# A mixer-and-MLP block on one core: time-mix one tile further ahead, attention output after all gate pieces

## The chip, the cores and the metric

The kernel runs on one core of a Trainium2 chip. Its time is the device time of one execution in microseconds. The median of three runs is 2456.21 us (2453.73 to 2457.01).

## What is computed

Eight sequences of 1024 tokens with 512 channels go through one block: an RWKV time-mix with adaptive layer norm, and a gated MLP (hidden size 1408) whose activations and weights are rounded to FP4 in blocks of 16.

```python
sa, ca, ga, sb, cb, gb = modulation(c, wmod)          # per sequence; ga, gb kept at least 0.25 in size
h = layernorm(x) * (1 + ca) + sa
x = x + ga * time_mix(h)                              # below
h = layernorm(x) * (1 + cb) + sb
x = x + gb * (Q(silu(Q(h) @ Q(w_gate).T) * (Q(h) @ Q(w_up).T)) @ Q(w_down).T)

def time_mix(x):                                      # shifted = x one token earlier
    k, v, r = (x * m + shifted * (1 - m)) @ W.T  for each of key, value, receptance; r = sigmoid(r)
    out_t = (num + exp(tf + k_t) * v_t) / (den + exp(tf + k_t))        # scan over the tokens
    num, den = td * num + exp(k_t) * v_t, td * den + exp(k_t)
    return (r * out) @ Wo.T + bo

def Q(x):                                             # blocks of 16 along the last axis
    scale = max(max|x| / 6, 1e-12);  return fp4_grid(x / scale) * scale
```

## The kernel before

The 64 tiles are of 128 tokens each, eight to a sequence. After a first block that prepares the weights (some 180 us), five engines run a software pipeline: each has a function `step(g)` that lists, in a fixed order written out by hand, its share of the work of several tiles at once. `each_step` (L301) calls it for the tiles ahead of a hardware loop, in the loop (`Fori`, seven rounds of eight steps), and for the tiles behind it. Between the engines only semaphores count: `nth(engine, sem, tile, k)` is the value that the k-th signal for a tile brings.

Every matrix operand is held as a high and a low part of 16 bits, so each product is three matmuls per 128 rows of the contraction. In a step for tile g the kernel before does:

- TensorE (PE, L1153): gate and up product of g in four pieces (`gate_and_up`, L1140; piece i uses two of four banks, and pieces 2 and 3 reuse those of 0 and 1, so they wait for silu and gated product of piece i-2); between pieces 1 and 2 the projection Wo of tile g+1 (`project`, L1126); then the k, v, r products of tile g+3 (L1172 to 1192), the transposes of the normalised input of tile g+5 (L1197), and the down product of g in two parts (`down`, L1205), each of which waits for its half of `h2T`. Projection and down product share the bank `ps_o`.
- VectorE (DVE, L965): `fin` (down result of g-1 times its gate), the gated products (`gated`), statistics of the input of g+5, the token mix of g+4, and three FP4 roundings. A rounding is `quantise` with passes k = 1 to 8: block maximum, scale, reciprocal, product (4), then, once ACT has squared the row, two roundings (5, 6) and, once POOL has the scale's two parts, the high and low result (7, 8). `q0` and `q1` round the halves of the hidden row of g, `qx` the normalised row `hx` of g+1. In between stand the attention output of g+1 (eviction into `tq` L1006, add to `x2` L1013, statistics L1017), `x2 += fin` for g-1 (L1032), and the wkv of g+3: product, four scans, quotient with a reciprocal (L1105) of 3.35 us.
- ScalarE (ACT, L908): silu of the four pieces (L901), the squares (L365), the casts of the mixed input (L894), exp and tanh of k and r, layer norm's scale and shift (L255, and L933 into `hx`), and 24 activations that make the two shares of the mixed input from the transposes (L287).
- GpSimd (POOL, L817): low parts of the mixed input (L814), low part of the wkv output (L838), the scales' parts (`scale_parts`, L370 to 374), the norm factors (`norm_factors`, L388 to 393), the affine of `hx` (L856, L858), the wkv carry (L871, L831), and the bias add `x2 += tab[0]` for g+2 (L879), which waits until the DVE's reciprocal is next.
- SyncE (SP, L754): input and residual loads, the per-sequence table `tab`, the DMA transposes of `h2l` into `h2T` (L779, two for each half) and of `hxl` into `xT` (L800), and the store of the finished tile (L785).

Of the kernel before, what the change touches and what calls it, by code (L numbers as in the profile page):

```python
# [29 lines left out]
def rwkv_swiglu_kernel(nc, x, time_decay, time_first, share_k, share_v, share_r, wk, wv, wr, wo, bo,  # L30
# [11 lines left out]
    with ctx:  # L42
# [3 lines left out]
        def sem(name):  # L46
# [105 lines left out]
        dn_t, fin_v = sem("dn_t"), sem("fin_v")  # L152

        PER = {ln1_v: 2, ln1_p: 4, ln1_s: 1, ln1_t: 1, hT_s: 25, mix_v: 1, kinh_s: 3, kinl_p: 3,
               kvr_t: 3, exp_s: 2, cin_p: 2, cout_p: 2, wkv_v: 12, rwh_s: 1, rwl_p: 1,
               o_t: 1, o_v: 4, o_p: 4, o_s: 1, aff_p: 2, bias_p: 1, xq_v: 8, xq_s: 1, xq_p: 3, xt_in: 16,
               gu_t: 4, sg_s: 4, h2_v: 4, hq_v: 16, hq_s: 2, hq_p: 6, ht_in[0]: 32, ht_in[1]: 32, dn_t: 1, fin_v: 2}
# [227 lines left out]
        def norm_factors(eng, st, s, done):  # L386

            nc.gpsimd.tensor_scalar(st[:, 8:9], st[:, 7:8], EPS, None, ALU.add).then_inc(s, 1)  # L388
            nc.gpsimd.tensor_scalar(st[:, 10:11], st[:, 6:7], -1.0, None, ALU.mult).then_inc(s, 1)
            eng.wait_ge(s, reg(eng, done(1)))  # L390
            nc.gpsimd.tensor_tensor(st[:, 9:10], st[:, 8:9], mhalf[:, :], ALU.pow).then_inc(s, 1)  # L391
            eng.wait_ge(s, reg(eng, done(3)))
            nc.gpsimd.tensor_tensor(st[:, 11:12], st[:, 9:10], st[:, 10:11], ALU.mult).then_inc(s, 1)
# [356 lines left out]
        with nc.Block() as block:  # L750

            @block.sync
            def _(sp):
                def step(g):  # L754
                    t, j = g
                    n, m, o = later(g, 6), later(g, 2), later(g, -1)
                    if runs(n):
                        ln1_load(sp, n)
                    if runs(m):

                        if past(later(m, -4)):
                            sp.wait_ge(stored[m[1] % 4], came(sp, later(m, -4), 4))
                        sp.dma_start(x2[:, m[1] % 4, :], tile_of(xt, m)).then_inc(xr_in[m[1] % 4], 16)
                    if runs(g) and j % SEQ == 0:

                        if past(o):
                            sp.wait_ge(fin_v, nth(sp, fin_v, o, 1))
# [17 lines left out]
                    n = later(g, 1)  # L786
                    if runs(later(g, 2)) and (j + 2) % SEQ == 0:

                        if past(n):
                            sp.wait_ge(o_v, nth(sp, o_v, n, 1))  # L790
                            sp.wait_ge(aff_p, nth(sp, aff_p, n))
                        sp.dma_start(tab[:, 0:4, :], mod_of(t + (j + 2) // SEQ)[:, 0:4, :].to_broadcast([P, 4, H])
                                     ).then_inc(tab_in, 16)
# [14 lines left out]
            def _(pool):  # L808
# [8 lines left out]
                def step(g):  # L817
                    t, j = g
                    p = later(g, 3)
                    if runs(p):  # L820

                        oc = 2 * (p[1] % 2)
                        if past(later(p, -1)):
                            pool.wait_ge(wkv_v, nth(pool, wkv_v, later(p, -1), 9))
                        if past(later(p, -1)):
                            pool.wait_ge(cout_p, nth(pool, cout_p, later(p, -1)))
                        for n, s in enumerate((num, den)):
                            if p[1] % SEQ < 2:
                                nc.gpsimd.memset(s[:, :, 0:1], 0.0).then_inc(cin_p, 1)
                            else:  # L830
                                nc.gpsimd.tensor_copy(s[:, :, 0:1], carry[:, n, oc:oc + 2].unsqueeze(2)).then_inc(cin_p, 1)  # L831
                    p = later(g, 2)
                    if runs(p):

                        cp, oc = (p[1] // 2) % 2, 2 * (p[1] % 2)

                        pool.wait_ge(rwh_s, nth(pool, rwh_s, p))
                        nc.gpsimd.tensor_tensor(rw[:, cp, 1, oc:oc + 2, :], th[:, :, :], rw[:, cp, 0, oc:oc + 2, :],  # L838
                                                ALU.subtract).then_inc(rwl_p, 1)
# [405 lines left out]
```

## Time and profile before

| | before |
|---|---|
| median of three runs | 2456.21 us |
| the profiled execution | 2449.58 us, span 2447.4 us |
| busy share of the span | PE 89%, DVE 87%, ACT 55%, POOL 54% |
| mean granted clock of TensorE | 0.962 |
| one round of the loop (8 tiles) | 276.24 us |

The page's busy shares are means over the whole span; the preparation ahead of the pipeline is in them. The table of stretches gives them for one round of the loop, where each engine repeats the same eight steps. The views of waits, lines and instructions in order of time tell which engine stood idle in front of which instruction and what released it.

### The profile page before, as it was taken

The page shows a single profiled execution, that of the slowest core. Times are in us where ns is not written, and L with a number is a line of the kernel's source. Part 1 is how long each engine was busy: PE and PEld are TensorE (multiplying, and loading weights), DVE is VectorE, ACT ScalarE, POOL GpSimd, SP SyncE. Part 2 cuts the span into 40 slices and gives each one's busy share as a digit, 9 for nine tenths or more (in the row PEclk, how much of TensorE's full clock was granted, in tenths as well). Part 3 has the DMA queues.
Part 4 walks back from the last instruction along what each step waited for, and adds up shares of the span by engine and source line. Part 5 has one row for each costly group of instructions (what it writes and reads, how often), then busy time and mean ns, then how long its engine had stood idle before and what let it go on. Part 6 is the DMA issues. An engine that isn't in the chain of part 4 may idle for free.

```text
span 2447.4 us, 51506 instructions
## 1 busy us (share of the span) xinstructions
PE 2178.6 (89%) x14272; PEld 1400.7 (57%) x14272; DVE 2139.9 (87%) x3368; ACT 1343.4 (55%) x2792; POOL 1317.4 (54%) x1936
## 2 busy tenths in 40 slices
PE   4425999999999999999999999999999999999987
PEld 1314556665566656665566656665666656666653
DVE  7965999898989989898999989898989989899975
ACT  3455655555655655555555655565555655565421
POOL 6724555565455555665456545655556545655431
PEclk9657999999999999999999999999999999999999
DMA  5400222222222222222222222222222222221221
GB/s 168 161 9 35 49 53 59 68 53 50 59 59 63 57 50 59 63 57 51 59 56 61 61 53 59 63 57 51 59 57 60 61 53 59 63 58 45 50 46 41
DMA packets 302451, 146.84 MB, mean 60 GB/s; under 512 B 266929, under 2 KB 266929, under 8 KB 301113
## 3 DMA queue, kind: packets, MB, share of 16 engines
q1 hardware_dynamic: 295200, 143.01, 24.1%
q8 instruction: 126, 2.06, 0.3%
q10 hardware_dynamic: 6944, 0.29, 0.2%
q14 instruction: 181, 1.47, 0.2%
HBM read 63.47 MB, written 16.86 MB: 33 GB/s over the span
## 4 chain that ended last, share of the span: by engine, by line
DVE 26%; PE 19%; POOL 18%; issue 18%; ACT 6%; DMA 3%; DVEq 1%; POOLq 1%; SPq 1%; ACTq 0%
PE bank L1122 13%; POOL mixed L814 5%; PE bank L1210 4%; DVE nq L355 4%; DVE tq L353 4%; DVE mixed L1076 3%; POOL hx L858 3%; POOL hx L856 3%; DMA h2T<-h2l 3%; ACT hx L933 2%; ACT mixed L894 2%; POOL st L391 2%; DVE amax L345 2%; PE bank L1136 2%; DVE h2l L360 2%
## 5 line engine op out<-in xcount | busy, mean ns | idle before, releaser
L1122 PE MATMUL bank<-w_gu,xT 128*128 128x352 f16 x6144 | 939.2, 313 | 12.3 <-DMA xT<-hxl 11.7
L1122 PEld LDWEIGHTS bank<-w_gu,xT 128*128 128x128 f16 x6144 | 600.4, 98 | 349.6 <-issue 13.0
L1210 PE MATMUL bank<-w_dn,h2T 128*128 128x512 f16 x2112 | 496.5, 390 | 109.9 <-DMA h2T<-h2l 109.9
L1122 PE MATMUL bank<-mixed,w_pr 128*128 128x256 f16 x4608 | 515.8, 273 | 12.6 <-POOL mixed L814 12.4
L1122 PEld LDWEIGHTS bank<-mixed,w_pr 128*128 128x128 f16 x4608 | 451.8, 98 | 71.7 <-ACT mixed L894 12.8
L1210 PEld LDWEIGHTS bank<-w_dn,h2T 128*128 128x128 f16 x2112 | 205.8, 100 | 376.5 <-DMA h2T<-h2l 135.3
L901 ACT ACTIVATE sg<-bank 128x352 f32<-128x352 f32 x256 | 118.5, 463 | 447.7 <-PE bank L1122 447.4
L287 ACT ACTIVATE mixed<-bank,a_now 128x128 f32<-128x128 f32 x768 | 278.5, 555 | 0.0
L287 ACT ACTIVATE before<-bank,a_before 128x128 f32<-128x128 f32 x768 | 273.6, 477 | 1.4 <-PE bank L264 1.3
L871 POOL COPY carry<-num 128x2 f32<-128x2 f32 x64 | 19.0, 298 | 424.9 <-DVE den L1093 424.9
L814 POOL TENSOR_TENSOR mixed<-mixed 128x512 f16<-128x512 f32 x192 | 235.5, 1256 | 11.0 <-ACT mixed L894 11.0
L1105 DVE RECIPROCAL ek<-ek 128x512 f32<-128x512 f32 x64 | 214.6, 3353 | 2.2
L838 POOL TENSOR_TENSOR rw<-th,rw 128x512 f16<-128x512 f32 x64 | 76.6, 1197 | 225.9 <-ACT rw L919 225.9
L370 POOL TENSOR_SCALAR sneg<-amax 128x44 f32<-128x44 f32 (+1 forms) x222 | 148.2, 667 | 89.4 <-DVE amax L345 70.6
L1136 PE MATMUL bank<-w_pr,rw 128*128 128x512 f16 x768 | 177.8, 381 | 15.5 <-POOL rw L838 13.6
L365 ACT ACTIVATE sq<-h 128x704 bf16<-128x704 f32 (+1 forms) x143 | 111.3, 779 | 143.7 <-DVE h L351 143.7
L388 POOL TENSOR_SCALAR st<-st 128x1 f32<-128x1 f32 x128 | 131.2, 1025 | 79.3 <-DVE st L384 73.7
L1070 DVE SCALAR_TENSOR_TENSOR h<-bank,sg 128x352 f32<-128x352 f32 x256 | 132.5, 518 | 33.7 <-ACT sg L901 33.4
L353 DVE SCALAR_TENSOR_TENSOR tq<-sq,h 128x704 f32<-128x704 bf16 (+1 forms) x143 | 125.3, 876 | 17.3 <-ACT sq L365 14.9
L894 ACT CAST mixed<-mixed 128x512 f16<-128x512 f32 x192 | 106.0, 615 | 60.5 <-DVE mixed L1076 60.5
L951 ACT ACTIVATE th<-bank 128x512 f32<-128x512 f32 x64 | 38.2, 597 | 172.2 <-PE bank L1122 172.2
L1136 PEld LDWEIGHTS bank<-w_pr,rw 128*128 128x128 f16 x768 | 74.0, 98 | 101.4 <-issue 18.6
(118 smaller groups left out, 3157.8 us busy)
## 6 DMA issues: line engine op xcount, KB each, us to landing
xa<-in_L_attn_x_dram SPq DMA_DIRECT2D x64, 256.0 KB, 2.7
x<-in_L_attn_x_dram SPq DMA_DIRECT2D x64, 256.0 KB, 2.7
out_dram<-x SPq DMA_DIRECT2D x64, 256.0 KB, 2.1
tab<-mod_dram SPq DMA_DIRECT2D x8, 1024.0 KB, 4.8
h2T<-h2l SPq DMA_TRANSPOSE x256, 2.7
x<-in_L_wmod_dram SPq DMA_DIRECT2D x3, 1024.0 KB, 5.1
mixed<-in_L_wmod_dram SPq DMA_DIRECT2D x3, 1024.0 KB, 6.2
mixed<-in_L_ffn_w_down_dram SPq DMA_DIRECT2D x4, 704.0 KB, 6.0
```

The costliest lines, as they stand in the source:

```text
L287: nc.scalar.activation(dst[:, m, k, :], ps_t[:, k * P:(k + 1) * P], ACT.Identity, scale=table[:, m, 0, k, at_seq(seq)], bias=table[:, m, 1 ...
L353: ins = nc.vector.scalar_tensor_tensor(tmp, sq[:, 0:n], C0, src, ALU.add, ALU.add)
L370: nc.gpsimd.tensor_scalar(n_, amax[:, slot, 0:nb], -factor / 6.0, -factor * TINY, ALU.mult, ALU.min).then_inc(s, 1)
L388: nc.gpsimd.tensor_scalar(st[:, 8:9], st[:, 7:8], EPS, None, ALU.add).then_inc(s, 1)
L814: nc.gpsimd.tensor_tensor(kin[:, m, 1, :, at:at + P], now[:, m], kin[:, m, 0, :, at:at + P], ALU.subtract).then_inc(kinl_p, 1)
L894: nc.scalar.copy(kin[:, m, 0, :, at:at + P], now[:, m]).then_inc(kinh_s, 1)
L901: nc.scalar.activation(sg[:, i % 2, :], bank[2 * (i % 2)][:, 0:PIECE], ACT.Silu, scale=1.0 / (SQ * SW)).then_inc(sg_s, 1)
L1070: nc.vector.scalar_tensor_tensor(h2[:, half, at:at + PIECE], bank[2 * (i % 2) + 1][:, 0:PIECE], 1.0 / (SQ * SW), sg[:, i % 2, :], ALU.mult ...
L1105: nc.vector.reciprocal(ek[:, :, :], ek[:, :, :]).then_inc(wkv_v, 1)
L1122: last = nc.tensor.matmul(out, left[k][a], right[k][b], start=(k == 0 and i == 0), stop=(k == n - 1 and i == 2))
L1136: last = nc.tensor.matmul(ps_o[:, :], rw[:, cp, a, k, at:at + P], w_pr[:, 3, b, k, :], start=(k == 0 and i == 0), stop=(k == KC - 1 and i ...
L1210: last = nc.tensor.matmul(ps_o[:, :], h2T[:, a, k, :], w_dn[:, b, k, :], start=(k == 0 and i == 0), stop=(k == IC - 1 and i == 2))
```

## The change

Two things move. The time-mix of a tile runs one step earlier with respect to its MLP: in step g the input load, statistics, norm and transposes are those of g+6, mix and casts those of g+5, k/v/r, exp, tanh and wkv those of g+4, the wkv output's parts those of g+3, and projection, attention output, norm and affine those of g+2. The rounding `qx` stays with g+1, so `hx` of a tile is finished a step before it is rounded.

Within the step the projection follows all four gate pieces; on the DVE the first half of `qx` comes after `q0`'s pass 4 and `q1` runs without it, the attention output is evicted in `q1` (into the buffer of `ekv`) and added after `q1`, ahead of the second half of `qx`. `x2 += fin` goes from the DVE to POOL, and with the bias add to a place between the row's and `q1`'s scales; POOL's affine takes the bias add's place under the reciprocal. On ACT the normalise into `hx` stands between the two dozens of share activations, and squares, exp and tanh change places. `norm_factors` loses the separate negate. In the hunks below n, n2, p3, p4, n5, q are the tiles g+1, g+2, g+3, g+4, g+5, g+6 and o is g-1, except on TensorE. New orders in a step: ACT: silu 0, cast of the wkv output, silu 1, casts of the mixed input, silu 2, square 0, `ln1_normal`, square of `hx`, silu 3, square 1, exp, tanh, `ln1_last`, `ln1_before`, normalise into `hx`, `ln1_now`. DVE: `fin`, gated 0, statistics of the input, mix, gated 1, q0's 1 to 4, qx's 1 to 4, q0's 5 and 6, gated 2, q0's 7 and 8, gated 3, q1's 1 to 4, eviction, q1's 5 to 8, add and statistics, qx's 5 to 8, wkv. On SP the table load moves to the head of the step, and the store waits for POOL's add.

```diff
         def norm_factors(eng, st, s, done):
             nc.gpsimd.tensor_scalar(st[:, 8:9], st[:, 7:8], EPS, None, ALU.add).then_inc(s, 1)
-            nc.gpsimd.tensor_scalar(st[:, 10:11], st[:, 6:7], -1.0, None, ALU.mult).then_inc(s, 1)
...
-            nc.gpsimd.tensor_tensor(st[:, 11:12], st[:, 9:10], st[:, 10:11], ALU.mult).then_inc(s, 1)
+            nc.gpsimd.tensor_scalar(st[:, 11:12], st[:, 6:7], st[:, 9:10], -1.0, ALU.mult, ALU.mult).then_inc(s, 1)
...
-            for j in range(-4, FIRST):
+            for j in range(-5, FIRST):
                 step((0, j))
...
@@ SyncE, step @@
+                    if runs(n2) and (j + 2) % SEQ == 0:
+                        if past(n):
+                            sp.wait_ge(o_v, nth(sp, o_v, n, 1))
+                            sp.wait_ge(bias_p, nth(sp, bias_p, n))
+                            sp.wait_ge(aff_p, nth(sp, aff_p, n))
+                        sp.dma_start(tab[:, 0:4, :], mod_of(t + (j + 2) // SEQ)[:, 0:4, :].to_broadcast([P, 4, H])
+                                     ).then_inc(tab_in, 16)
...
                     transposes(0, 0, 5)
                     if runs(o):
-                        sp.wait_ge(fin_v, nth(sp, fin_v, o))
+                        sp.wait_ge(fin_p, nth(sp, fin_p, o))
                         sp.dma_start(tile_of(ot, o), x2[:, o[1] % 4, :]).then_inc(stored[o[1] % 4], 16)
...
@@ GpSimd, step, behind the scales of q0 @@
+                    if runs(n):
+                        pool.wait_ge(xq_v, nth(pool, xq_v, n, 1))
+                        scale_parts(pool, NB, 2, SQ, xq_p, lambda k: count(xq_p, n, k))
+                    if runs(n2):
+                        if runs(g):
+                            pool.wait_ge(hq_v, nth(pool, hq_v, g, 8))
+                        pool.wait_ge(xr_in[n2[1] % 4], came(pool, n2, 4))
+                        pool.wait_ge(tab_in, reg(pool, (t + (n2[1] // SEQ + 1)) * 16))
+                        nc.gpsimd.tensor_tensor(x2[:, n2[1] % 4, :], x2[:, n2[1] % 4, :], tab[:, 0, :], ALU.add).then_inc(bias_p, 1)
+                    if runs(o):
+                        pool.wait_ge(fin_v, nth(pool, fin_v, o))
+                        nc.gpsimd.tensor_tensor(x2[:, o[1] % 4, :], fin[:, :], x2[:, o[1] % 4, :], ALU.add).then_inc(fin_p, 1)
                     if runs(g):
                         pool.wait_ge(hq_v, nth(pool, hq_v, g, 9))
                         scale_parts(pool, NBH, 1, SQ, hq_p, lambda k: count(hq_p, g, 3 + k))
...
+                        norm_factors(pool, st2, o_p, lambda k: count(o_p, n2, k))
...
+                        if runs(p4):
+                            pool.wait_ge(wkv_v, nth(pool, wkv_v, p4, 9))
+                        pool.wait_ge(o_s, nth(pool, o_s, n2))
+                        nc.gpsimd.tensor_tensor(hx[:, :], hx[:, :], tab[:, 2, :], ALU.mult).then_inc(aff_p, 1)
...
@@ ScalarE, step, behind ln1_before @@
+                    if runs(n2):
+                        if runs(n):
+                            act.wait_ge(xq_v, nth(act, xq_v, n, 6))
+                        act.wait_ge(o_p, nth(act, o_p, n2))
+                        nc.scalar.activation(to_pairs(hx[:, :]),
+                                             plain(x2[:, n2[1] % 4, :]), ACT.Identity,
+                                             scale=st2[:, 9:10], bias=st2[:, 11:12]).then_inc(o_s, 1)
+                    if runs(q):
                         for m in range(3):
                             ln1_now(act, q, m)
@@ VectorE, step, behind gated 1 and q0(1) to q0(4) @@
                     if runs(n):
+                        dve.wait_ge(aff_p, nth(dve, aff_p, n))
+                        for k in range(1, 5):
+                            qx(k)
                     if runs(g):
                         dve.wait_ge(hq_s, nth(dve, hq_s, g, 1))
                         q0(5)
+                        q0(6)
                         gated(g, 2)
-                        q0(6)
...
                         q0(7)
                         q0(8)
-                    if runs(o):
-                        dve.wait_ge(fin_v, nth(dve, fin_v, o, 1))
-                        nc.vector.tensor_tensor(x2[:, o[1] % 4, :], fin[:, :], x2[:, o[1] % 4, :], ALU.add).then_inc(fin_v, 1)
-                    if runs(g):
                         gated(g, 3)
                         dve.wait_ge(h2_v, nth(dve, h2_v, g, 4))
                         for k in range(1, 5):
                             q1(k)
+                    if runs(n2):
+                        dve.wait_ge(o_t, nth(dve, o_t, n2))
+                        nc.vector.scalar_tensor_tensor(attn, ps_o[:, :], 1.0 / (SQ * SW), tab[:, 1, :],
+                                                       ALU.mult, ALU.mult).then_inc(o_v, 1)
                     if runs(g):
                         dve.wait_ge(hq_s, nth(dve, hq_s, g, 2))
                         for k in range(5, 9):
                             q1(k)
...
@@ TensorE, step; n is later(g, 2), was later(g, 1) @@
-                        gate_and_up(g, 0)
-                        gate_and_up(g, 1)
+                        for i in range(4):
+                            gate_and_up(g, i)
                      if runs(n):
                         project(t, n)
-                    if runs(g):
-                        gate_and_up(g, 2)
-                        gate_and_up(g, 3)
-                    p = later(g, 3)
+                    p = later(g, 4)
```

## Rows read from the trace of the kernel before

**Rows 1.** Stretches: busy us (instructions) of PE, PEld, DVE, ACT, POOL; clock, DMA.

```profile
1450.09:1726.33 276.24, 262.29 (x1736) 169.57 (x1736) 249.21 (x393) 160.20 (x336) 154.83 (x224) 0.99 0.24 58
```

**Rows 2.** Waits, PE and DVE, 1450 to 1726.3: waiter, releaser, total us, times, longest.

```profile
PE bank L1210 <- DMA h2T<-h2l: 12.9, 8, 3.9
...
DVE amax L345 <- POOL hx L858: 10.1, 8, 1.9
DVE fin L985 <- issue: 2.5, 1, 2.5
DVE h2l L360 <- POOL slo L374: 2.3, 5, 0.5
DVE h L1070 <- ACT sg L901: 1.9, 3, 1.2
```

**Rows 3.** Timeline, one step, PE and SP: start, us, engine, line, [idle before].

```profile
1492.25 7.32 PE L1122 MATMUL bank<-w_gu,xT 128*128 128x352 f16 x48
1499.41 2.75 PE L1136 MATMUL bank<-w_pr,rw 128*128 128x512 f16 x12
...
1509.16 8.02 PE L1122 MATMUL bank<-mixed,w_pr 128*128 128x256 f16 x72
...
1518.60 2.61 SPq L779 DMA_TRANSPOSE h2T<-h2l  x2
...
1522.78 4.06 PE L1210 MATMUL bank<-w_dn,h2T 128*128 128x512 f16 x18 [1.92 <-DMA h2T<-h2l]
...
1526.67 7.32 PE L1122 MATMUL bank<-w_gu,xT 128*128 128x352 f16 x48
```

**Rows 4.** Timeline, the same step, DVE, and ACT's square for q0.

```profile
1497.27 0.68 DVE L985 SCALAR_TENSOR_TENSOR fin<-bank,tab 128x512 f32<-128x512 f32 x1
...
1503.54 0.87 DVE L351 TENSOR_TENSOR h<-h,bank 128x704 f32<-128x704 f32 x1
...
1504.44 0.79 ACT L365 ACTIVATE sq<-h 128x704 bf16<-128x704 f32 x1 [1.07 <-DVE h L351]
...
1509.60 0.68 DVE L1032 TENSOR_TENSOR x<-fin,x 128x512 f32<-128x512 f32 x1
...
1510.20 0.52 DVE L1070 SCALAR_TENSOR_TENSOR h<-bank,sg 128x352 f32<-128x352 f32 x1
...
1515.22 0.69 DVE L345 TENSOR_REDUCE amax<-hx 128x32 f32<-128x512 f32 x1 [1.95 <-POOL hx L858]
```

**Rows 5.** Lines, DVE, 1450 to 1726.3: busy us, mean ns, idle before.

```profile
L1013 DVE TENSOR_TENSOR x<-tq,x 128x512 f32<-128x512 f32 x8 | 7.2, 897 | 0.0
```

**Rows 6.** Timeline: DVE and POOL operations that overlap, in four steps.

```profile
1470.84 1.39 DVE L1013 TENSOR_TENSOR x<-tq,x 128x512 f32<-128x512 f32 x1
...
1504.33 0.70 DVE L1013 TENSOR_TENSOR x<-tq,x 128x512 f32<-128x512 f32 x1
...
1516.15 0.92 POOL L374 TENSOR_TENSOR slo<-sneg,shi 128x44 f16<-128x44 f32 x1 [0.15 <-POOL shi L372]
...
2370.39 1.26 POOL L879 TENSOR_TENSOR x<-x,tab 128x512 f32<-128x512 f32 x1
2370.62 1.58 DVE L351 TENSOR_TENSOR hx<-hx,inv 128x512 f32<-128x512 f32 x1
```

**Rows 7.** Timeline, POOL: first and last of six scale operations, q1's and the row's.

```profile
1515.27 0.37 POOL L370 TENSOR_SCALAR sneg<-amax 128x44 f32<-128x44 f32 x1
...
1518.75 0.33 POOL L374 TENSOR_TENSOR slo<-sneg,shi 128x32 f16<-128x32 f32 x1 [0.15 <-POOL shi L372]
```

**Rows 8.** Timeline, ACT: first dozen of share activations, and the next silu 0.

```profile
1520.53 4.27 ACT L287 ACTIVATE before<-bank,a_before 128x128 f32<-128x128 f32 x12
...
1530.45 0.46 ACT L901 ACTIVATE sg<-bank 128x352 f32<-128x352 f32 x1 [0.16 <-PE bank L1122]
```

**Rows 9.** Timeline, fill of the pipeline: first attention eviction, first gate product.

```profile
234.24 0.69 DVE L1006 SCALAR_TENSOR_TENSOR tq<-bank,tab 128x512 f32<-128x512 f32 x1 [5.43 <-PE bank L1136]
...
249.79 9.13 PE L1122 MATMUL bank<-w_gu,xT 128*128 128x352 f16 x48 [7.29 <-DMA xT<-hxl]
```

More of the change, by code:

```diff
@@ L954, in step @@
                         square(sqx[:, :], hx[:, :]).then_inc(xq_s, 1)
+                    if runs(g):
+                        silu(g, 3)
+                        square_half(g, 1)
+                    if runs(p4):
+                        if past(later(p4, -1)):
+                            act.wait_ge(wkv_v, nth(act, wkv_v, later(p4, -1)))
+                        act.wait_ge(kvr_t, nth(act, kvr_t, p4, 1))
+                        nc.scalar.activation(ek[:, :, :], both(ps_k), ACT.Exp, scale=1.0 / (SX * SW)).then_inc(exp_s, 1)
+                    if runs(p4):
+                        if past(later(p4, -1)):
+                            act.wait_ge(rwl_p, nth(act, rwl_p, later(p4, -1)))
+                        act.wait_ge(kvr_t, nth(act, kvr_t, p4, 3))
+                        nc.scalar.activation(th[:, :, :], both(ps_r), ACT.Tanh, scale=0.5 / (SX * SW)).then_inc(exp_s, 1)
                     if runs(q):
+                        ln1_last(act, q)
                         for m in range(3):
                             ln1_before(act, q, m)
+                    if runs(n2):
+                        if runs(n):
[4 more added lines that the diff above has]
+                                             scale=st2[:, 9:10], bias=st2[:, 11:12]).then_inc(o_s, 1)
+                    if runs(q):
                         for m in range(3):
@@ L966, in step @@
                     t, j = g
-                    o, n, n1, n4, p = (later(g, k) for k in (-1, 1, 5, 4, 3))
+                    o, n, n2, p4, n5, q = (later(g, k) for k in (-1, 1, 2, 4, 5, 6))
+                    attn = ekv[:, :, :].rearrange("p u n -> p (u n)")
                     def q0(k):
@@ L983, in step @@
                         dve.wait_ge(dn_t, nth(dve, dn_t, o))
+                        if past(later(o, -1)):
+                            dve.wait_ge(fin_p, nth(dve, fin_p, later(o, -1)))
                         dve.wait_ge(gb_in, (t + (o[1] // SEQ + 1)) * 16)
@@ L1045, in step @@
                             q1(k)
-                    if runs(n):
-                        qx(3)
-                        qx(4)
-                    if runs(p):
-                        wkv_product(p)
+                    if runs(n2):
+                        dve.wait_ge(o_v, nth(dve, o_v, n2, 1))
+                        dve.wait_ge(bias_p, nth(dve, bias_p, n2))
+                        nc.vector.tensor_tensor(x2[:, n2[1] % 4, :], attn, x2[:, n2[1] % 4, :], ALU.add).then_inc(o_v, 1)
+                        dve.wait_ge(o_v, nth(dve, o_v, n2, 2))
+                        if past(later(n2, -1)):
+                            dve.wait_ge(o_p, nth(dve, o_p, later(n2, -1)))
+                        nc.vector.bn_stats(st2[:, 0:6], x2[:, n2[1] % 4, :]).then_inc(o_v, 1)
+                        aggregate(dve, st2, o_v, count(o_v, n2, 3))
                     if runs(n):
```

203 lines of the change are left out of this document (70 added, 133 removed).

## The prediction

> **What bounds the kernel now.** I read the table of stretches first. One round of the loop, eight tiles, takes 276.24 us, 34.53 us a tile [rows 1]; seven such rounds are 56 of the 64 tiles. In it the PE is busy 262.29 us and the DVE 249.21, too close for the shares to decide. The waits decide. The DVE's are 10.1 us for POOL's affine on the normalised row `hx`, 2.5 at the loop's back-edge, 2.3 for POOL's scales and 1.9 for a silu; the PE's are 12.9 for `h2T` [rows 2]. The chain of waits (part 4 of the page) runs through the first: DVE mix, ACT's casts, POOL's low parts, scales and norm factors, ACT's normalise, POOL's two affine adds, then the DVE's first pass on `hx` (qx1), and from there the DVE through both halves and the wkv to its next step.
>
> In the timeline of one clean step the PE starts gate 0 at 1492.25 and the next tile's at 1526.67, 34.42 us, of which 1.92 are the wait ahead of the down product's second part [rows 3]. So the PE alone needs 32.50 a tile. The DVE goes from `fin` at 1497.27 with one wait over 1 us, the 1.95 in front of qx1 [rows 4]. The DVE with its waits sets the step; the PE waits for what it produces.
>
> **The DVE's time, edit by edit.** Below, q0 and q1 are the eight passes on the two halves of the hidden row, qx those on the normalised row; times in a step count from the PE's gate 0.
>
> - The DVE's own time is a tile less the four waits above, (10.1 + 2.5 + 2.3 + 1.9) / 8 = 2.10: 34.53 - 2.10 = 32.43.
> - `x2 += fin` leaves the DVE: from 1509.60 to the next start at 1510.20, 0.60 us [rows 4].
> - The attention add moves away from POOL's low parts. Its mean in the round is 0.897 us [rows 5]; it takes 0.70 in one step and 1.39 in another [rows 6]. At its new place POOL has nothing to do but wait for it: 0.20 gained.
> - Own time after: 32.43 - 0.60 - 0.20 = 31.63.
> - The wait for `hx` goes, 10.1 / 8 = 1.26 a tile. The affine then runs under the wkv reciprocal of the step before, where the bias add runs now, some 8 us ahead of qx1.
>
> What is late next:
>
> - The back-edge stays, 2.5 / 8 = 0.31.
> - q0's k7 waits for POOL's scales as now, mean 2.3 / 8, say 0.25 (0 to 0.5): POOL still does the three low parts first, and on the DVE qx1 to qx4 take the place of the attention's four passes, of like size.
> - q1's k5 now has only the eviction between k4 and itself. From k4's start to the end of ACT's square is 1503.54 to 1505.23, 1.69 us, and k4 and the eviction fill about 0.80 + 0.60 of it [rows 4]: 0.35 lost (0.2 to 0.5).
> - q1's k7 waits for scales that now stand in POOL's queue behind two adds of 1.26 us (the bias add's time, [rows 6]; `fin`'s add has its shape). q1's scales and the row's took POOL from 1515.27 to 1519.08, 3.8 us [rows 7]; with both adds 6.3. The DVE needs about 6.9 from q0's k7 to q1's k7 (6.6 from gated 3, worked out below, and 0.3 for the passes at the ends): 0.2 (0 to 0.5).
> - qx4, with two operands in SBUF, meets the third low part: 0.2 (0 to 0.9, the excess of 1.58 over 0.69 in [rows 6]).
>
> Sum of the waits 0.31 + 0.25 + 0.35 + 0.20 + 0.20 = 1.31, step 32.94. With the unknown ones at zero it is 31.9, under the PE's 32.50, and the PE sets it. With all at their upper ends it is 31.63 + 0.31 + 2.4 = 34.3. I take the middle, because three of these waits are measured now in some form.
>
> **Port.** Beside POOL's low parts a DVE add takes 1.39 instead of 0.70; beside the bias add a DVE product on `hx` takes 1.58; and one of POOL's smallest operations, `slo`, takes 0.92 beside the DVE's k5 [rows 6]. [...] In the order written out here, bias and `fin` add fall on gated 3, q1's k1 to k4 and the eviction, which read PSUM or one SBUF operand. Gated 0 to gated 3 is 12.3 now (1497.87 to 1510.20, [rows 4]); without the `fin` add and the shorter waits 11.3, so gated 3 is at 16.2, k5 at 20.2 and the two adds at 17.0 to 19.7: a cover of 0.5 us. If it is gone, a collision costs the DVE 0.7 to 0.9.
>
> **The PE's edits.** Four gate pieces in a row take away the projection, some 2.6 us, between gate 1 and gate 2. Gate 2 reuses gate 0's banks and so waits for the DVE's first gated product, which now starts 0.6 after `fin` at 1497.27 and ends about 6.1 us after gate 0's start; gate 1 ends at 7.16 (1499.41, [rows 3]). Cover 1.0 us at the least: silu 0 is done at 4.24 (1530.45 + 0.46 - 1526.67, [rows 8]), and a product straight after it ends at 4.9. Beyond that the PE waits one for one. The projection ends at 16.9, the DVE reaches its eviction at 19.2. For `h2T`: gated 3 to the first transpose of the second half is 8.40 us now (1510.20 to 1518.60); without the 1.95 wait and qx1, qx2 (0.83), with eviction and square wait (0.95), 6.6. Gated 3 at 16.2 gives 22.8, and 4.2 from the transposes' start to the PE's start [rows 3] gives 27.0. The PE wants it at 28.6: gates 14.3, projection 2.6, and 11.7 from the k/v/r products to the wait (1509.16 to 1520.86). That wait, 12.9 / 8 = 1.6 us a tile, goes with 1.6 to spare.
>
> **ACT, SP, POOL.** ACT's normalise now stands between the two dozens of share activations (4.27 us a dozen), with the table load and silu 0 queued behind. Silu 0 started 0.16 us after gate 0 ended [rows 8], so ACT is nearly late now: silu 0 slips by 0.2 to 0.9, the gated product to 4.6 to 4.9. The DVE itself arrives at about 4.9, so I cost it at nothing; without that cover up to 0.9. On SP the input load moves a step closer to its use, and the residual load, the table and the store's wait move relative to the transposes. The loads are issued before a step begins and read 5 us into it or later: nothing. The table load waits for the affine, done near 2.4, with q0's transposes behind it at 15. The store waits for POOL's add near 19.7, and q1's transposes are queued behind it at 22.2: cover 2.5 us. The negate dropped from each norm, two a tile, only helps POOL's cover.
>
> **Fill and drain.** The time-mix now has one more tile in front of the first gate piece. Now it is 15.5 us from the first attention eviction at 234.24 to the first gate at 249.79 [rows 9]. After, two dozens of share activations (8.6, [rows 8]), the mix of a later tile (three times the elements of a 0.7 pass, some 1.8) and the next tile's four attention passes (some 2.4) come in between, with a wait or two: an estimate of 14 us (8 to 18). The last add on POOL costs 0.6 more than on the DVE. In the four last tiles I take neither gain nor loss.
>
> **Sum.** 56 x (34.53 - 32.94) = 89 us less, 14.6 more: -74. The profiled execution took 2449.6 us (span 2447.4); the median 2456.2 is 6.6 higher. So 2375 on its scale, 2382 as a median.
>
> **Rivals.**
>
> - PE floor: POOL's waits are covered and the step is 32.50. 56 x 2.03 = 114 less, 14.6 more: 2357, and 2345 if fill and drain cost next to nothing. For it: the DVE without the doubtful waits needs 31.9. Against: those waits exist today.
> - Port: both adds slip past 20.2 onto k5, or the scales come late. One collision of 0.8 a tile over the forecast, 33.7: 2425. For it: 0.5 us of cover. Against: POOL's order there is held by the DVE's own passes.
> - Slower: the same lock, with POOL so late that both adds hit k5 and k6, and the affine runs out of the reciprocal onto the two products after it. It decides from 34.53 - 14.6 / 56 = 34.27 a tile, 1.33 over the forecast, because the fill has to be paid: two collisions of 0.7 to 0.9. Three give 35.3, 56 x 0.8 = 45 more, with the fill 2515; a step just where it was, 2471.
> - It doesn't do what it says: the wait only moves from qx1 to q0's k7, the step stays near 34.3, no change, 2456.
>
> **How the numbers follow.** Forecast (32.6 to 33.3, 2365 to 2402) 0.45; PE floor 0.25; port 0.16; no change 0.02; slower 0.12. The range from 2342 to 2440 takes in the first three. What a measurement can tell from no change is about 0.2%, 5 us: faster 0.86, same 0.02, slower 0.12.
>
> **What would show it.** Right: `amax<-hx` vanishes from the DVE's waits, `h2T` nearly so from the PE's; rounds of 260 to 266 us; POOL's new add beside q1's k1 to k4 with no DVE operation over its usual length; the first gate near 264. Wrong: a new PE wait for `h` or `sg` at gate 2; DVE waits for `slo` over 1 us; long products on `th` after the reciprocal; a normalise that holds up silu 0.

## The result, and the profile after

| | before | after |
|---|---|---|
| median | 2456.61 us (2453.73 to 2458.78, four runs) | 2382.24 us (2381.82 to 2384.75, four runs) |
| ratio | | 0.970 (0.9683 to 0.9717) |
| the profiled execution | 2449.58 us, span 2447.4 us | 2382.26 us, span 2380.6 us |
| one round of the loop | 276.24 us | 265.6 us |

The forecast was 2382. The rest of this text asks how far its terms were right, and not only their sum.

First the page of the kernel after, and its table of stretches for one round (busy us and instructions of PE, PEld, DVE, ACT, POOL; then clock and DMA), as in [rows 1]:

```profile
span 2380.6 us, 51622 instructions
...
PE 2161.6 (91%) x14272; PEld 1399.9 (59%) x14272; DVE 2145.7 (90%) x3304; ACT 1338.2 (56%) x2790; POOL 1316.7 (55%) x1872
```

```profile
1468.20:1733.80 265.60, 259.87 (x1738) 169.56 (x1737) 250.54 (x385) 159.62 (x336) 153.97 (x216) 1.00 0.27 60
```

The round is 10.6 us shorter, 33.2 us a tile. The DVE has eight instructions less, one a tile, yet its busy time is not smaller than in [rows 1] (250.54 against 249.21). So something in it became longer. The waits in that round, to be laid beside [rows 2]:

```profile
PE bank L1202 <- DMA h2T<-h2l: 3.8, 5, 1.1
PE bank L1116 <- DMA xT<-hxl: 1.0, 1, 1.0
PE bank L1116 <- DVE h L1064: 1.0, 1, 1.0
...
DVE fin L990 <- issue: 3.3, 1, 3.3
DVE tq L353 <- ACT sq L365: 2.0, 8, 0.3
```

The DVE's wait for `hx`, 10.1 us before, is gone; the PE's for `h2T` fell from 12.9 to 3.8. Left are the loop's back-edge and 0.25 us a tile in front of q1's pass 5. Within a round the steps from `fin` to `fin` were 33.5 to 36.5 us before. After, they are one of 35.3 to 36.2 with the back-edge (the jump of the loop to its start), one of 33.1, and otherwise 32.74.

One of the 32.74 steps, in order of time (start, us, engine, line, operation; in brackets the idle time before and its releaser), as in [rows 3, 4, 6 to 8]:

```profile
1500.94 0.68 DVE L990 SCALAR_TENSOR_TENSOR fin<-bank,tab 128x512 f32<-128x512 f32 x1
...
1505.83 3.39 POOL L813 TENSOR_TENSOR mixed<-mixed 128x512 f16<-128x512 f32 x3
...
1507.55 0.68 DVE L345 TENSOR_REDUCE amax<-hx 128x32 f32<-128x512 f32 x1
...
1508.26 1.00 DVE L347 TENSOR_SCALAR inv<-amax 128x32 f32<-128x32 f32 x1
...
1513.44 0.51 DVE L1064 SCALAR_TENSOR_TENSOR h<-bank,sg 128x352 f32<-128x352 f32 x1
1513.95 1.27 POOL L854 TENSOR_TENSOR x<-x,tab 128x512 f32<-128x512 f32 x1 [0.81 <-DVE h2l L360]
1513.99 0.89 DVE L345 TENSOR_REDUCE amax<-h 128x44 f32<-128x704 f32 x1
...
1515.18 1.28 POOL L857 TENSOR_TENSOR x<-fin,x 128x512 f32<-128x512 f32 x1
1515.62 0.89 DVE L351 TENSOR_TENSOR h<-h,bank 128x704 f32<-128x704 f32 x1
1516.43 0.68 DVE L1029 SCALAR_TENSOR_TENSOR ekv<-bank,tab 128x512 f32<-128x512 f32 x1
...
1517.37 0.89 DVE L353 SCALAR_TENSOR_TENSOR tq<-sq,h 128x704 f32<-128x704 bf16 x1 [0.25 <-ACT sq L365]
...
1529.14 3.35 DVE L1099 RECIPROCAL ek<-ek 128x512 f32<-128x512 f32 x1
1529.40 1.27 POOL L877 TENSOR_TENSOR hx<-hx,tab 128x512 f32<-128x512 f32 x1 [0.65 <-DVE ek L1096]
...
1530.81 1.27 POOL L879 TENSOR_TENSOR hx<-hx,tab 128x512 f32<-128x512 f32 x1
...
1532.91 0.46 ACT L901 ACTIVATE sg<-bank 128x352 f32<-128x352 f32 x1
1533.68 0.68 DVE L990 SCALAR_TENSOR_TENSOR fin<-bank,tab 128x512 f32<-128x512 f32 x1
```

The reader is to see three things. POOL's bias and `fin` adds lie at 1513.95 to 1516.46, beside q1's passes 1 to 4 and ahead of pass 5 at 1517.37: no DVE operation there is over its usual length, and 0.9 us of cover is left. POOL's affine runs under the reciprocal and ends at 1532.08, some 8 us ahead of the next step's first pass on `hx`. And qx's pass 2 on `inv`, 128 x 32 elements, takes 1.00 us; it ends at 1509.26, when POOL's third low part ends (1509.22). The groups by line and shape (busy us, mean ns) put a number to that, first for the round after, then for the round before:

```profile
L347 DVE TENSOR_SCALAR inv<-amax 128x32 f32<-128x32 f32 x8 | 8.0, 1002 | 0.3
...
L347 DVE TENSOR_SCALAR bank<-amax 128x44 f32<-128x44 f32 x16 | 3.3, 207 | 0.6
```

```profile
L347 DVE TENSOR_SCALAR inv<-amax 128x32 f32<-128x32 f32 x8 | 1.4, 181 | 0.3
```

The same operation took 181 ns before and 1002 after: 0.82 us a tile. Its twin for q0 and q1, a little larger, writes to PSUM and takes 207 ns. The end of the same trace has both cases. In each of the 59 tiles in which a low part is under way when the pass starts, the pass ends 0.04 us behind that low part; where it started late in it, at 2203.07, it took 0.52 us. In the four last tiles POOL has no low parts any more, and the pass takes 0.18 us again, though it stands at the same new place.

The chain of waits between 1500.9 and 1567 (start, us, engine, line, count) is all PE. From one pass of gate pieces to the next:

```profile
1513.54 7.86 PE bank L1116 x72
1521.40 0.44 PE bank L264 x4
1521.84 7.12 PE bank L1202 x33
1528.96 14.32 PE bank L1116 x96
1543.28 2.59 PE bank L1132 x12
```

14.32 + 2.59 + 7.86 + 0.44 + 7.12 = 32.33: what the PE needs a tile. The DVE's step, 32.74, is 0.4 above it. Two engines now end nearly together.

Last the fill of the pipeline, as in [rows 9]:

```profile
236.24 0.69 DVE L1029 SCALAR_TENSOR_TENSOR ekv<-bank,tab 128x512 f32<-128x512 f32 x1 [6.47 <-PE bank L1132]
...
263.98 0.69 DVE L1038 TENSOR_TENSOR x<-ekv,x 128x512 f32<-128x512 f32 x1 [5.27 <-POOL x L854]
...
270.94 4.23 PE L1116 MATMUL bank<-w_gu,xT 128*128 128x352 f16 x18 [11.10 <-DMA xT<-hxl]
```

The first gate starts at 270.94 instead of 249.79.

Where the span's 66.7 us went, by the starts of `fin` in both traces: up to the first one, 289.6 before and 309.3 after, 19.7 more; the next 57 intervals took 1962.4 and take 1886.4, 76.0 less; the last six took 191.4 and take 180.2, 11.2 less; what follows is 0.8 longer. 19.7 - 76.0 - 11.2 + 0.8 = -66.7.

### The profile page after: what moved, and what is told of

It is laid out like the page before. It is cut to its first block, busy times and chain, and to the rows that moved or that the text cites. A ratio compares the mean times of both kernels' runs of the same rounds, so it can differ in the third digit from the quotient of the medians.

```text
span 2380.6 us, 51622 instructions
## 1 busy us (share of the span) xinstructions
PE 2161.6 (91%) x14272; PEld 1399.9 (59%) x14272; DVE 2145.7 (90%) x3304; ACT 1338.2 (56%) x2790; POOL 1316.7 (55%) x1872
## 4 chain that ended last, share of the span: by engine, by line
DVE 34%; PE 29%; issue 19%; DMA 4%; ACT 2%; DVEq 2%; SPq 2%; POOL 1%; POOLq 0%; ACTq 0%
PE bank L1116 20%; PE bank L1202 8%; DVE amax L345 5%; DVE tq L353 5%; DMA h2T<-h2l 3%; DVE h L1064 3%; DVE nq L355 3%; DVE h2l L360 3%; DVE h L351 2%; DVE inv L347 2%; DVE bank L349 2%; ACT sq L365 2%; SPq L786 1%; PE bank L1132 1%; DVE ek L1096 1%
## 5 line engine op out<-in xcount | busy, mean ns | idle before, releaser
L1116 PE MATMUL bank<-w_gu,xT 128*128 128x352 f16 x6144 | 929.4, 313 | 20.6 <-DMA xT<-hxl 14.7
L1202 PE MATMUL bank<-w_dn,h2T 128*128 128x512 f16 x2112 | 481.4, 383 | 46.1 <-DMA h2T<-h2l 40.7
L388 POOL TENSOR_SCALAR st<-st 128x1 f32<-128x1 f32 x128 | 116.9, 913 | 315.3 <-DVE st L384 314.8
L813 POOL TENSOR_TENSOR mixed<-mixed 128x512 f16<-128x512 f32 x192 | 217.0, 1158 | 11.2 <-ACT mixed L894 11.2
L370 POOL TENSOR_SCALAR sneg<-amax 128x44 f32<-128x44 f32 (+1 forms) x222 | 118.5, 534 | 101.0 <-DVE amax L345 82.7
L374 POOL TENSOR_TENSOR slo<-sneg,shi 128x44 f16<-128x44 f32 (+1 forms) x222 | 138.5, 624 | 31.0 <-POOL shi L372 25.4
L871 POOL COPY carry<-num 128x2 f32<-128x2 f32 x64 | 19.7, 308 | 219.9 <-DVE den L1087 194.7
```

The source lines that it names most:

```text
L370: nc.gpsimd.tensor_scalar(n_, amax[:, slot, 0:nb], -factor / 6.0, -factor * TINY, ALU.mult, ALU.min).then_inc(s, 1)
L374: nc.gpsimd.tensor_tensor(l_, n_, h_, ALU.subtract).then_inc(s, 1)
L813: nc.gpsimd.tensor_tensor(kin[:, m, 1, :, at:at + P], now[:, m], kin[:, m, 0, :, at:at + P], ALU.subtract).then_inc(kinl_p, 1)
L1116: last = nc.tensor.matmul(out, left[k][a], right[k][b], start=(k == 0 and i == 0), stop=(k == n - 1 and i == 2))
L1202: last = nc.tensor.matmul(ps_o[:, :], h2T[:, a, k, :], w_dn[:, b, k, :], start=(k == 0 and i == 0), stop=(k == IC - 1 and i == 2))
```

## The experiments

Eight kernels were run, each against the kernel before on the same chip (its medians there: 2455.72 beside the first four, 2453.15 beside b1, b2 and c1, 2454.93 beside d1). The theory: after the change the DVE alone sets the step; it is 31.67 us of own time, the lock in qx's pass 2 (the DVE's operation is held until POOL's ends, 0.82 us) and the square's wait; the PE is the next bound. The rivals: the PE's floor sets it already, or the gain comes from another of the change's parts than the forecast said.

### a1: qx's passes 2 and 3 in PSUM

```diff
-        ps_inv = [ps_t[:, n * NBH:(n + 1) * NBH] for n in range(2)]
+        ps_inv = [ps_t[:, n * NBH:(n + 1) * NBH] for n in range(3)]
...
-                                 xq_v, lambda k: count(xq_v, n, k), pairs=True, ready=...)
+                                 xq_v, lambda k: count(xq_v, n, k), pairs=True, inv_ps=ps_inv[2], ready=...)
...
                             pe.wait_ge(hq_v, nth(pe, hq_v, g, 12))
+                        elif runs(later(g, 1)):
+                            pe.wait_ge(xq_v, nth(pe, xq_v, later(g, 1), 4))
```

> The changed kernel, with the reciprocal scale of the normalised row (passes 2 and 3 of qx) kept in PSUM, as those of the two halves are, instead of SBUF. In the changed kernel pass 2 of qx takes 1.00 us beside POOL's low parts, 0.18 in the kernel before. Rival 1 (the 0.82 is a semaphore or a fixed cost of that pass at its new place): pass 2 stays near 1.0, 2382. Rival 2 (the PE sets the step already): pass 2 falls, the time stays at 2382.

Measured: 2345.77 us (2344.83 to 2347.30), ratio to before 0.9546 (0.9530 to 0.9562), 36.5 less than after. The groups by line of the DVE, 1200 to 1500, and its waits there:

```profile
L347 DVE TENSOR_SCALAR bank<-amax 128x32 f32<-128x32 f32 x9 | 1.8, 195 | 0.3
```

```profile
DVE fin L990 <- issue: 2.8, 1, 2.8
DVE tq L353 <- ACT sq L365: 2.6, 10, 0.3
```

The 1002 ns are 195 again, and that is nearly the whole gain: 0.81 x 57 steps would be 46 us, of which the PE's floor keeps some. The steps are 31.83 as long as the DVE sets them (after a back-edge, while it catches up) and then 32.33, the PE's number. The edit also puts one operand of pass 4 into PSUM, but that pass had its usual 692 ns already in the kernel after, so it is pass 2 that gained. a1 beats both kernels. In it the PE is the bound: in a stretch of 260 us (1400 to 1660) its busy time is 259.17.

### a2: the `fin` add back on the DVE

```diff
 # GpSimd
-                    if runs(o):
-                        pool.wait_ge(fin_v, nth(pool, fin_v, o))
-                        nc.gpsimd.tensor_tensor(x2[:, o[1] % 4, :], fin[:, :], x2[:, o[1] % 4, :], ALU.add).then_inc(fin_p, 1)
 # VectorE, behind q0(8)
+                    if runs(o):
+                        dve.wait_ge(fin_v, nth(dve, fin_v, o, 1))
+                        nc.vector.tensor_tensor(x2[:, o[1] % 4, :], fin[:, :], x2[:, o[1] % 4, :], ALU.add).then_inc(fin_v, 1)
```

> The changed kernel with x2 += fin back on the DVE, ahead of gated piece 3 as in the kernel before; POOL loses its add and the store waits for the DVE. Theory (the DVE's own order sets the step): 0.60 a tile in full on about 60 tiles, 36 us: 2418 us (2410 to 2424). Rival (the PE sets the step, the DVE has room): at most 0.2 a tile, 2382 to 2394.

Measured: 2414.38 us (2413.51 to 2419.24), ratio 0.9825 (0.9809 to 0.9842), 32.1 more than after. The steps are 33.35, 0.61 above 32.74. The lock stays:

```profile
L347 DVE TENSOR_SCALAR inv<-amax 128x32 f32<-128x32 f32 x24 | 24.1, 1004 | 0.8
...
L1018 DVE TENSOR_TENSOR x<-fin,x 128x512 f32<-128x512 f32 x23 | 15.6, 678 | 0.0
```

In the new order the add costs the DVE what the forecast said, 0.60 a tile, and POOL's copy of it costs nothing: it is the DVE, not the PE, that sets the step.

### a3: the projection between the second and the third gate piece

```diff
-                        for i in range(4):
-                            gate_and_up(g, i)
+                        gate_and_up(g, 0)
+                        gate_and_up(g, 1)
                     if runs(n):
                         project(t, n)
+                    if runs(g):
+                        gate_and_up(g, 2)
+                        gate_and_up(g, 3)
```

> The changed kernel with the projection back between gate pieces 1 and 2; all else as changed, so the projection is still that of tile g+2. Theory (the gain is from running the time-mix a tile ahead and from what left the DVE; the PE's order matters little): 2382 to 2395. Rival (the gate pieces in a row are what pays, since they bring gated piece 3 and with it the second half of h2T 2.6 us forward): most of the gain goes, 2420 or more.

Measured: 2402.61 us (2401.12 to 2405.09), ratio 0.978 (0.9764 to 0.9796), 20.4 more than after; steps of 33.18. That lies between what the two expected. The DVE now waits for the square of q0 as well as for q1's (15 waits, up to 0.6, in 300 us). In order of time:

```profile
1520.48 0.46 ACT L901 ACTIVATE sg<-bank 128x352 f32<-128x352 f32 x1 [3.12 <-PE bank L1116]
...
1520.84 0.78 ACT L365 ACTIVATE sq<-h 128x704 bf16<-128x704 f32 x1
1521.65 0.99 DVE L353 SCALAR_TENSOR_TENSOR tq<-sq,h 128x704 f32<-128x704 bf16 x1 [0.26 <-ACT sq L365]
```

ACT stands 3.12 us in front of silu 2 for the PE's third piece, and q0's square is queued behind it: the DVE gets it late. So the order of the pieces on the PE, which the forecast held to be worth nothing, is worth 0.44 us in half of the steps (28 of 57; the others stay near 32.74 and 33.1, but for the back-edge). That makes 15.6 us over the 57 intervals, and 4.8 more are lost in the last six. d1 below asks how much of that is ACT's queue.

### a4: four of the projection's twelve matmuls

```diff
-                        for i, (a, b) in enumerate(((0, 0), (0, 1), (1, 0))):
+                        for i, (a, b) in enumerate(((0, 0),)):
...
-                                                    start=(k == 0 and i == 0), stop=(k == KC - 1 and i == 2))
+                                                    start=(k == 0 and i == 0), stop=(k == KC - 1 and i == 0))
```

> The changed kernel with 4 of the projection's 12 matmuls (the products with a low part are left out): the PE's time a tile falls by 8 matmuls of 0.21 us, from 32.33 to about 30.6. Theory (DVE sets the step): 2370 to 2382, since only the PE's losses at the loop's back-edge can shrink. Rival (PE sets the step): 1.7 a tile until the DVE's 32.74 less its waits is reached, 2345 or less.

Measured: 2384.40 us (2383.47 to 2385.58), ratio 0.9703 (0.9687 to 0.972): no gain. It lies 2.4 us above the theory's range; in its trace the first `fin` comes 1.8 us later than in the kernel after. The time taken from the PE stands in its waits between 1200 and 1500:

```profile
PE bank L1202 <- DMA h2T<-h2l: 15.0, 9, 2.9
```

The kernel after has 4.3 us there in the same stretch, so 10.7 more in nine steps, 1.2 a step of the 1.7 that the eight matmuls left out would take at 2.59 / 12 each. Of the other 0.5, some 0.4 stands in the down product: its 33 matmuls a step take 391 ns on average instead of 379, and the granted clock of the stretch is 0.99 instead of 1.00. Most steps remain 32.74. The PE is not the bound of the kernel after. With a2 this settles the first rival.

### b1: the kernel before, without the affine's shift add

```diff
...
                         nc.gpsimd.tensor_tensor(hx[:, :], hx[:, :], tab[:, 2, :], ALU.mult).then_inc(aff_p, 1)
-                        pool.wait_ge(aff_p, nth(pool, aff_p, n, 1))
-                        nc.gpsimd.tensor_tensor(hx[:, :], hx[:, :], tab[:, 3, :], ALU.add).then_inc(aff_p, 1)
```

> The kernel before with the second of POOL's two affine operations on the normalised row (the shift, L858) left out; so the row isn't shifted. Theory (in the kernel before the chain through ACT and POOL to the first pass on the row sets the step; its wait is 1.26 us a tile): the chain is 1.3 to 1.4 us shorter, the wait for it vanishes from the DVE, and 1.26 on 60 tiles is gained: 2380 us (2372 to 2392). Rival (the PE, waiting for h2T, sets the step, or the DVE is late elsewhere anyway): 2445 or more, with the 1.26 showing up in front of another instruction of the DVE.

Measured: 2402.38 us (2399.50 to 2403.24), ratio 0.9788 (0.9771 to 0.9804): 50.8 us less than before, where the theory wanted 73. The DVE's waits between 1200 and 1476:

```profile
DVE h2l L360 <- POOL slo L374: 2.7, 5, 0.5
DVE fin L983 <- issue: 2.4, 1, 2.4
DVE h L1068 <- ACT sg L899: 1.3, 2, 1.1
DVE amax L345 <- POOL hx L856: 1.2, 5, 0.3
```

The wait for `hx` falls to 1.2 us in this stretch; the kernel before has 9.0 in the same one (10.1 in the round of [rows 2]). That is 7.8 us or 0.98 a tile, and the round falls from 276.2 to 269.5, 0.84 a tile. The time is neither in the theory's range nor in the rival's, but much nearer to the theory. So this wait was on the path, and a shorter chain to it alone brings 46.7 of the 76.0 us that the change gains over the 57 intervals. What is lacking between 0.98 and 0.84 is in other waits of the DVE: in this stretch 1.2 us for squares that weren't there before and 0.9 more for `slo`, less 1.1 for silus.

### b2: the kernel before, with the `fin` add on POOL

```diff
 # VectorE
-                    if runs(o):
-                        dve.wait_ge(fin_v, nth(dve, fin_v, o, 1))
-                        nc.vector.tensor_tensor(x2[:, o[1] % 4, :], fin[:, :], x2[:, o[1] % 4, :], ALU.add).then_inc(fin_v, 1)
...
 # GpSimd, behind the bias add; SyncE's store waits for it, behind xT's transpose
+                    if runs(o):
+                        if runs(p):
+                            pool.wait_ge(wkv_v, nth(pool, wkv_v, p, 9))
+                        pool.wait_ge(fin_v, nth(pool, fin_v, o))
+                        nc.gpsimd.tensor_tensor(x2[:, o[1] % 4, :], fin[:, :], x2[:, o[1] % 4, :], ALU.add).then_inc(fin_p, 1)
```

> The kernel before with x2 += fin moved from the DVE to POOL alone, behind the bias add under the reciprocal; the store goes to the end of SP's step, since the sum is ready only then. Theory (in the kernel before the add stands in the stretch that the wait for the normalised row covers): the DVE's wait in front of qx's first pass grows by 0.6 and the time stays, 2450 to 2462. Rival (the 0.60 us is on the path already, as the DVE's own sum would have it): 0.60 on 60 tiles less, 2420.

Measured: 2436.82 us (2432.96 to 2441.11), ratio 0.9937 (0.9918 to 0.9955): 16 us less, between the two. The wait for `hx` does not go; the DVE's waits between 1200 and 1476:

```profile
DVE amax L345 <- POOL hx L858: 11.2, 8, 1.9
DVE h2l L360 <- POOL slo L374: 3.9, 8, 0.5
```

The theory was that POOL sets the step before, through `hx`, and that time freed on the DVE turns into a longer wait there. It does: the kernel before has 9.0 and 1.8 us of these two waits in the same stretch. Yet 16 us are left. For some steps of a round the order of time shows why: the add holds up POOL's norm factor (L391, one column), which is on the way to `hx`. First the kernel before, then b2:

```profile
1509.60 0.68 DVE L1032 TENSOR_TENSOR x<-fin,x 128x512 f32<-128x512 f32 x1
1509.73 0.98 POOL L391 TENSOR_TENSOR st<-st,mhalf 128x1 f32<-128x1 f32 x1
```

```profile
1291.42 0.57 POOL L391 TENSOR_TENSOR st<-st,mhalf 128x1 f32<-128x1 f32 x1
```

0.98 beside the add, 0.57 without it: 0.4 us on the very path through POOL, and the steps of 34.15 with such a row became 33.75. That the norm factor carries this gain is read from these rows; it was not tried by itself. The other steps don't follow it. In two or three of a round's eight the norm factor takes 1.31 us in the kernel before, beside a rounding pass of q0 (L355) and not beside the add. One of these, 35.5 us long with 1.4 us of waits for silus, became 33.75, which is 1.7 of the 2.4 us that a round gains; two steps of 33.5 became 33.75 and 34.05. Why the long step shrank was not found.

### c1: a1, with POOL's bias add first in the two steps of the fill

```diff
+                    if runs(n2) and not runs(g):
+                        pool.wait_ge(xr_in[n2[1] % 4], came(pool, n2, 4))
+                        pool.wait_ge(tab_in, reg(pool, (t + (n2[1] // SEQ + 1)) * 16))
+                        nc.gpsimd.tensor_tensor(x2[:, n2[1] % 4, :], x2[:, n2[1] % 4, :], tab[:, 0, :], ALU.add).then_inc(bias_p, 1)
                     if runs(q):
                         ln1_factors(pool, q)
...
-                    if runs(n2):
+                    if runs(n2) and runs(g):
```

> The variant with the row's scale in PSUM, and in the two steps ahead of the first gate piece POOL's bias add stands at the head of its step instead of behind the low parts and the row's scales. Theory (5.3 us of the longer fill are the wait of the attention add for that bias add, which in the fill is late behind POOL's low parts): the first gate starts 4 to 5 us earlier than 270.9, 2341 us. Rival (another operation, ACT's share activations or the wkv, is late next): under 1.5 us, 2345.

Measured: 2344.05 us (2343.32 to 2345.07), ratio 0.9553 (0.9537 to 0.9569); a1 beside the first four kernels had 2345.77. The two ranges touch, so no clear gain. The 5.27 us wait of the attention add is gone, but the first gate starts only 2 us earlier:

```profile
261.00 1.37 DVE L353 SCALAR_TENSOR_TENSOR tq<-sqx,hx 128x512 f32<-128x512 bf16 x1 [1.25 <-ACT sqx L365]
...
262.41 1.52 DVE L355 SCALAR_TENSOR_TENSOR nq<-sqx,tq 128x512 f16<-128x512 bf16 x1
...
268.85 6.33 PE L1120 MATMUL bank<-w_gu,xT 128*128 128x352 f16 x30 [7.22 <-DMA xT<-hxl]
```

The norm factor and the low parts, pushed back by the add, come late instead. The DVE waits 1.25 us for the row's square, whose engine ACT stood waiting for that norm factor; qx's passes 5 and 6 now lie beside the low parts and take 1.37 and 1.52 us instead of 0.69; and pass 7 waits 0.91 us for POOL's scales. That loses 3.7 of the 5.3 us again. So this wait alone did not set the first gate: POOL has the same work in that step in any order. What the fill would take with less of it was not tried.

### d1: a3, with q0's square ahead of silu 2

```diff
-                        silu(g, 2)
                         square_half(g, 0)
+                        silu(g, 2)
```

> The changed kernel with the projection between gate pieces 1 and 2, as in the run at 2402.6 us, and on ACT the square of q0 moved ahead of silu 2. In that run the steps are 33.18 instead of 32.74 us, and the square of q0 stands in ACT's queue behind a silu 2 that comes 2.6 us later. Theory (the 20 us were ACT's queue: silu 2 waits for gate 2, the square and q0's pass 5 wait behind it): steps back to 32.74, 2380 to 2390. Rival (gated piece 3 or h2T comes too late because gate 3 ends 2.6 us later): 2398 or more.

Measured: 2398.12 us (2395.98 to 2399.08), ratio 0.9765 (0.9749 to 0.9782), which is the rival's side; the steps of 33.18 became 33.06. Of the 0.44 us that a3 lost in such a step, 0.12 comes back. What the DVE waits for instead:

```profile
1255.85 0.46 ACT L901 ACTIVATE sg<-bank 128x352 f32<-128x352 f32 x1 [1.90 <-PE bank L1116]
1256.35 0.53 DVE L1064 SCALAR_TENSOR_TENSOR h<-bank,sg 128x352 f32<-128x352 f32 x1 [0.42 <-ACT sg L901]
```

With the projection between, the last gate piece ends 2.6 us later, and the fourth gated product waits 0.42 us for silu 3. a3 hides this wait behind the one for the square; taking one away shows the other.

## Why the prediction was right, and where its terms were not

**The bound and the place of the gain: right.** The forecast said that the DVE with its waits sets the step, that `hx` is the wait to lose, and that the DVE still sets it afterwards, with the PE's floor some tenths below. a2 and a4 show the DVE as the bound of the kernel after, b1 that the wait for `hx` was on the path.

**The DVE's own time: right.** Forecast 31.63. A step of 32.74, less 0.25 for the square and 0.82 in qx's pass 2, is 31.67. The attention add has its 0.69 us at its new place (0.897 in [rows 5]), and the `fin` add's 0.60 came in full, by a2. In the kernel before, though, that 0.60 was not simply the DVE's: b2 gained 16 us by taking it away, not 34, and in part through POOL.

**The waits: the sum nearly right, the terms not.** Per tile:

| | forecast | measured |
|---|---|---|
| back-edge | 0.31 | 0.41 (3.3 / 8) |
| q0's pass 7 for POOL's scales | 0.25 | 0 |
| q1's pass 5 for the square | 0.35 | 0.25 |
| q1's pass 7 for POOL's scales | 0.20 | 0 |
| qx beside the third low part | 0.20 | 0.82 |
| sum | 1.31 | 1.48 |

The failed step is the last line. I looked for the collision with POOL's low parts at qx's pass 4, because it has two operands in SBUF, and gave it 0.2 (0 to 0.9). It falls on pass 2, a tiny operation with one operand in SBUF, for which the forecast has no term. That the range of 0 to 0.9 holds the 0.82 is luck: it was for another operation, and pass 4 had its usual 0.69. a1 shows that moving this one operation's output and the reciprocal's into PSUM brings 36 us. The Trainium skill (SBUF — State Buffer, Who interferes with whom) exempts a DVE instruction with at most one SBUF input only outside the two-port modes, and names `tensor_scalar` among the operations that can enter them. The trace agrees with it here: 181 ns with no low part under way, 1002 beside one, 195 into PSUM. Which mode the pass ran in no run shows. The forecast went by the number of SBUF operands alone, and that was not enough.

**`fin` and bias add on POOL: right.** They lie beside q1's passes 1 to 4 as the forecast put them, and lengthen nothing; the cover is 0.9 us instead of 0.5. The rival Port did take place in its mechanism, one collision of 0.8 a tile, but with the low parts and at another operation, and since two other waits came to nothing the step stayed at the forecast.

**The PE's floor: nearly right.** 32.33, forecast 32.50. As a rival for this kernel it was wrong; a1 reaches it, at 2345.8, where the rival was put at 2357, and at 2345 if the fill costs next to nothing.

**Two rows read amiss.** In [rows 6] the attention add takes 0.70 us in one step and 1.39 in another, and the forecast took the second for the step beside POOL's low parts. Both lie beside the third of them. Where the add begins first (1504.33, the low part at 1504.43), the add keeps its 0.70 and the low part takes 1.61 instead of 1.16; where the low part begins first (1470.52, the add at 1470.84), it is the other way about. So in the kernel before, POOL paid for this collision in many steps. And the 0.16 in front of silu 0 [rows 8] is the time that ACT stood idle, not the time since gate 0 ended; that ACT was nearly late holds all the same.

**The order on the PE: a term missing.** The forecast checked that four pieces in a row don't stop the PE (they do so once in a round, 1.0 us) and that the projection comes in time, and so gave the order no value. It has one: the last two gate pieces come 2.6 us earlier, and their silus and q0's square with them. a3 lost 20 us without it. The measured steps include this gain in the waits that did not come.

**ACT's slip: right.** Silu 0 runs at 1532.91, some 0.4 behind the end of gate 0, and the first gated product at 1534.28 has not waited for it.

**Steady steps, fill and drain: the total is right in part by luck, because errors cancel.** The forecast put 89 us on 56 steps and 14.6 on fill and end. Measured are 76 on 57 intervals, 20.5 on fill and end (19.7 + 0.8), and 11.2 gained in the last six intervals, where the forecast took nothing. So from one profiled execution to the other it is 67 us (2449.58 to 2382.26), not 74. The rest is a term of another kind: the forecast carried on the 6.6 us by which the profiled execution of before lay under its median, but that of after lies at its own (2382.26 and 2382.24). The steady gain is smaller because the steps with a back-edge are 35.3 to 36.2 and one more in each round is 33.1. The fill was mis-sized by its missing part: POOL's bias add stands behind the low parts and the scales there, and the attention add waits 5.27 us for it, besides a product on `th` of 1.63 us beside the affine. By c1 the first gate gains only 2 us when that wait goes, because POOL's other work then comes late. The last steps are shorter because the time-mix ends one step earlier: one of them has no k, v, r and no wkv any more and takes 26.55 us. So the pipeline's extra stage costs about 20 and gives back 11.

**Open.** a3's 0.44 is not wholly accounted for: 0.12 is q0's square behind silu 2, the rest goes with silu 3, but no run moved the last gate piece alone. What the fill costs at the least was not found, nor why b2's long step shrank. And no run took back the time-mix's earlier step by itself: that it removes the wait for `hx` is seen in the waits of the kernel after, and what that wait cost is known from b1.

## What to carry to other kernels

When a wait is moved from between two engines, list what the freed engine now runs beside the other one's long SBUF operations, the tiniest operations too: a small scale in SBUF cost 0.8 us a tile here, and in PSUM nothing. Where two engines end within a few tenths of each other, read the second's floor from its own chain first (32.33 here), for it says what any further gain on the first can bring. Count fill and drain apart, each from its first and last steps: one more stage in front costs at the start and gives some of it back at the end.

## What the runs showed of the hardware that was not expected

- A `tensor_scalar` on the DVE with one operand of 128 x 32 in SBUF and its output in SBUF is held up by a POOL `tensor_tensor` until that ends: 181 ns became 1002, with the end 0.04 us behind POOL's each time. The same operation with its output in PSUM takes 195 beside the same POOL work.
- The loser can be POOL's smallest operation: a power on one column takes 0.57 us alone, 0.98 beside a DVE add of two SBUF operands of 512 columns, and 1.31 beside a DVE rounding pass of two SBUF operands of 704.
- Of the DVE's attention add and POOL's third low part, the one that began first kept its time. In the 41 tiles of the kernel before in which the add began first, it took 0.68 to 0.71 us and the low part 1.60 to 1.63. In the 19 in which the low part began first, it took 1.15 to 1.17 and the add 1.23 to 1.67, ending 0.55 us behind the low part each time.
- The hardware loop's back-edge costs the DVE 2.4 to 3.5 us once in eight steps (over all ten traces), and the profile shows nothing that it waits for.
